# DLRM tower: hot chunks per group 4, 2, 3, 3 in place of 4, 3, 3, 2, with later turns, closer layers and a copy through DRAM

## The chip, the core and the metric

The kernel runs on one core of a Trainium2 chip. The time is the device time of one launch in microseconds (us), and a kernel's time is the median of several runs. TensorE (PE in the profile) multiplies matrices, VectorE (DVE) and ScalarE (ACT) work elementwise, GpSimd (POOL) issues the indirect DMAs that gather table rows, and SyncE (SP) issues the plain DMAs. Each engine works through its own instructions in order and waits on semaphores.

## The reference

2048 samples each have 40 categorical fields. Every field's id picks a row of 32 floats from its table, every pair of fields gets a bilinear product, and the 780 products with 16 dense inputs go through a three-layer perceptron:

```python
e = jnp.stack([tbl_0[ids[:, 0]], ..., tbl_39[ids[:, 39]]], axis=1)      # 2048 x 40 x 32
i, j = np.triu_indices(40, k=1)
z = jnp.einsum('bke,kef,bkf->bk', e[:, i], W, e[:, j])                  # W is 780 x 32 x 32
h = jnp.concatenate([z, dense_ctx], axis=1)                             # 796 columns
h = jnp.maximum(h @ W_top1 + b_top1, 0.0)                               # 512
h = jnp.maximum(h @ W_top2 + b_top2, 0.0)                               # 256
y = h @ W_top3
```

Tables have 1000, 1250, 12500 or 125000 rows. All is float32.

## The kernel before

**Groups, chunks, quads.** The batch is cut into 4 groups of 512 samples. The 40 fields are put in order of table size and cut into 10 chunks of 4 fields; a chunk of a group is a 128 x 512 tile of `e_t` (4 fields times 32 elements by samples). A quad takes two chunks and forms 16 of the field pairs: TensorE multiplies one chunk by the weights (`multiply`, line 1022, or 1016 for the few diagonal quads) into PSUM (`u_ps`), VectorE multiplies that by the other chunk (line 873, two instructions of 1.2 us), and TensorE sums the products over the 32 elements (`add`, line 1034). There are 50 quads in a group, 200 in all, numbered here as group:quad. Quads need their chunks in a fixed order: chunk 3 from quad 4 of its group, chunk 4 from quad 8, chunk 5 from 12, chunk 6 from 18, chunk 7 from 24, chunk 8 from 32, chunk 9 from 40.

**Two ways to get a chunk.** A *gathered* chunk is fetched by 16 indirect DMAs of GpSimd (line 652), 128 rows each, in the order of `GATHER_LIST` into a ring of 5 slots (`rows`), and then turned by VectorE with a transpose of 0.70 us (`turn_rows`, line 839), which waits for the rows. GpSimd goes on to a slot again when its chunk is turned. Gathers are numbered from 0 here. A *hot* chunk has only small tables, which lie in SBUF: in 8 or 10 slices of 125 table rows, a one-hot matrix is built from the ids and multiplied by the table slice on TensorE (line 958, 12 matmuls a slice; slices 8 and 9 of chunk 3 have one field and 3 matmuls), and ScalarE copies the sum out (line 674). One-hot matrices are built by VectorE (line 823, 0.74 us) or, for those that `on_act` names, by ScalarE (lines 739 and 742, 3.9 us together). `HOT` says how many of chunks 0, 2, 3, 4 are hot in each group: 4, 3, 3, 2. Hot steps are named (h, slice), with h counting the hot chunks from 0 in order of groups.

**The order is written out by hand.** `SIDE[n]` lists what is done beside quad n: turns (on VectorE, behind the products of the quad), hot slices, and steps of the perceptron of the group before (layer 1: 7 tiles for each of 4 output blocks; layer 2: 4 tiles for each of 2; layer 3), all of which TensorE runs between its quads. `place(g, q, steps)` puts steps at a quad, and `place_pairs(g, first, pairs, steps)` spreads steps evenly over so many pairs of quads; pair p is quads 2p+1 and 2p+2. Side steps share one PSUM bank (`shared_ps`), and each user waits until the one before was copied out (`s_drained`).

**The rest.** Of the seventh tile of z only 8 rows in each 32 are used. `spread_rest` (line 576) copies them four times into the slot `SPREAD_SLOT` with 16 small DMAs of SyncE, so that they can be used on any rows of TensorE's array; their first reader is quad 6 of the next group (line 1004).

Of the kernel before, what the change touches and what calls it, by code (L numbers as in the profile page):

```python
# [5 lines left out]
F32 = mybir.dt.float32  # L6
# [20 lines left out]

HOT = [4, 3, 3, 2]  # L30
# [258 lines left out]
place(0, 3, hot_chunk(0, 3)[:2])  # L289
place(0, 5, hot_chunk(0, 3)[2:6])  # L290
place(0, 7, hot_chunk(0, 3)[6:])
place_pairs(0, 4, 5, hot_chunk(1, 0))
place_pairs(0, 9, 4, hot_chunk(1, 1))
place_pairs(0, 13, 5, hot_chunk(1, 2))
place_pairs(0, 18, 2, early_steps(0, 2))
place_pairs(0, 21, 3, early_steps(0, 3))
for _c, _q in [(5, 10), (6, 16), (7, 22), (8, 30), (9, 38)]:
# [13 lines left out]

place_pairs(2, 0, 3, layer1_steps(1, 0))
place_pairs(2, 3, 3, layer1_steps(1, 1))
place_pairs(2, 6, 3, hot_chunk(3, 0))
place_pairs(2, 9, 3, layer1_steps(1, 2))
place_pairs(2, 12, 3, layer1_steps(1, 3))
place_pairs(2, 15, 2, layer2_steps(1, 0))
place_pairs(2, 17, 2, layer2_steps(1, 1))
place_pairs(2, 19, 1, [("layer3", 1)])
place_pairs(2, 20, 5, hot_chunk(3, 1))  # L320

place_pairs(3, 0, 3, layer1_steps(2, 0))
place_pairs(3, 3, 3, layer1_steps(2, 1))
# [8 lines left out]
for _g in range(1, GROUPS):  # L332
    place(_g - 1, 46, turn(_g, 1))
    if HOT[_g] < 3:
        place(_g, 0, turn(_g, 3))
    for _c, _q in [(4, 4), (5, 9), (6, 15), (7, 21), (8, 29), (9, 38)]:
        place(_g, _q, turn(_g, _c))


# [59 lines left out]
    return use("hot", HOT_LIST.index((g, HOT_IDS.index(c))))  # L399


def dlrm_kernel(nc, tables, hot_tables, ids, ids_hot, ids_first, ids_half, dense_t, w_int, w1, w1_rest, w1_last, b1, w2,
                b2, w3, out):
    with ExitStack() as ctx:
        def sb(name, shape, dt=F32):
# [140 lines left out]
        @block.sync  # L546
        def _(sp):
            def spread_ids(h):

                sp.wait_ge(s_hot, builds(slice_no(h - IDH_SLOTS + 1, 0), False))  # L550
                if builds(slice_no(h - IDH_SLOTS + 1, 0), True) > 0:
                    sp.wait_ge(s_hot_act, builds(slice_no(h - IDH_SLOTS + 1, 0), True))
                sp.dma_start(idh[:, h % IDH_SLOTS, :, :].rearrange("p f b -> p (f b)"),
                             ids_half[h:h + 1, :].to_broadcast([P, FPC * B])).then_inc(s_idh[h % IDH_SLOTS], 16)

            def table(c):
                first, last = table_at(c, 0) * E, table_at(c + 1, 0) * E
                sp.dma_start(words(c, stage(c)), hot_tables[:, first:last]).then_inc(s_tab[c], 16)

            def second_half_of_first_table():  # L560
                cols = slice(table_at(0, FPC // 2) * E, table_at(1, 0) * E)
                sp.dma_start(z_flat[:, stage_at + cols.start:stage_at + cols.stop], hot_tables[:, cols]).then_inc(
                    s_tab[0], 16)

            def w_piece(i):
                cols = slice(W_PIECES[i] * P, W_PIECES[i + 1] * P)
                sp.dma_start(w_sb[:, cols], w_int[:, cols]).then_inc(s_w[i], 16)

            def dense(g, t):
                sp.wait_ge(s_z_out, g * Z_TILES + z_order(t) + 1)  # L570
                for i, (tile, row) in enumerate(DENSE_RUNS):
                    if tile == t:
                        sp.dma_start(z_t[row:row + 2, z_slot(g, t), :],
                                     dense_t[2 * i:2 * i + 2, g * B:(g + 1) * B]).then_inc(s_dense[t], 16)

            def spread_rest(g):
                sp.wait_ge(s_dense[REST_TILE], 16 * sum(tile == REST_TILE for tile, _ in DENSE_RUNS) * (g + 1))
                if g >= 1:

                    sp.wait_ge(s_filled, max(use("layer1", g - 1, m) for m in range(N_M1)) + 1)  # L580
                for r in range(FPC):
                    for u in range(FPC):
                        sp.dma_start(z_t[E * r + REST * u:E * r + REST * u + REST, SPREAD_SLOT, :],
                                     z_t[E * u:E * u + REST, REST_SLOT, :]).then_inc(s_rest, 16)

            def result(g):
                sp.wait_ge(s_drained, use("layer3", g) + 1)
                sp.dma_start(out[ROW_TILES * g:ROW_TILES * g + ROW_TILES, :], y_sb[0:P:E, :]).then_inc(s_out, 16)

            sp.dma_start(ids_sb[:, 0:IDS_AT + BLOCKS], ids[:, 0:IDS_AT + BLOCKS]).then_inc(s_ids, 16)  # L590
            second_half_of_first_table()
            sp.dma_start(ids_sb[:, IDS_AT + BLOCKS:], ids[:, IDS_AT + BLOCKS:]).then_inc(s_ids_rest, 16)
            table(1)
# [24 lines left out]
            sp.dma_start(w3_sb[:], w3).then_inc(s_mlp_w, 16)
            sp.dma_start(b1_sb[:], b1).then_inc(s_mlp_w, 16)
            sp.dma_start(b2_sb[:], b2).then_inc(s_mlp_w, 16)  # L620
            for g in range(GROUPS):
                spreads = [h for h in range(IDH_SLOTS, len(HOT_LIST)) if HOT_LIST[h - IDH_SLOTS][0] == g + 1]
                for t in DENSE_TILES[:2]:
                    dense(g, t)
                for h in spreads[:1]:
                    spread_ids(h)
                for t in DENSE_TILES[2:]:
                    dense(g, t)
                for h in spreads[1:]:
# [28 lines left out]
        def _(act):  # L658
# [39 lines left out]
            def z_out(n):  # L698
                g, q = divmod(n, N_QUADS)
                if q in TILE_ENDS:  # L700
                    act.wait_ge(s_added, n + 1)
                    if q == TILE_ENDS[REST_TILE] and g == 0:

                        act.wait_ge(s_lo, LATE_CHUNK)
                    if q == TILE_ENDS[REST_TILE] and g >= 1:

                        act.wait_ge(s_rest, 16 * FPC * FPC * g)
                    act.copy(z_t[:, z_slot(g, TILE_ENDS.index(q)), :], z_ps[:]).then_inc(s_z_out, 1)  # L708

            act.dma_start(first_ids, ids_first).then_inc(s_first_ids, 16)  # L710
# [181 lines left out]
        def _(pe):  # L892
# [97 lines left out]
            def multiply(n):  # L990
# [200 lines left out]
```

## Time and profile before

| | us |
|---|---|
| median of 3 runs | 646.42 |
| lowest, highest | 643.82, 646.5 |
| the profiled execution, its own time | 645.0 |
| span of the profiled execution | 643.2 |
| TensorE busy, VectorE busy, GpSimd busy | 610.9, 549.6, 441.5 |

The mean granted clock of TensorE over the span was 0.994. Times in the trace are counted from the start of the span. The products of group 0 start at 30.1 us, those of group 1 at 178.4, group 2 at 324.4 and group 3 at 475.3; the last product ends at 625.1, and the tail of the perceptron takes the rest.

### The profile page before, as it was taken

The numbers are of one execution on the slowest core, as the hardware profiler recorded it, in microseconds if no ns is written. First come the engines' busy times: TensorE is split into PE (matmuls) and PEld (weight loads), VectorE is DVE, ScalarE is ACT, GpSimd is POOL, SyncE is SP. The second block draws the span as 40 slices with busy tenths as digits, with TensorE's granted clock in tenths as the row PEclk, the third lists the DMA queues.
The fourth block names the chain that finished last, engine by engine and source line by source line (L and its number), as shares of the span: only waits on it lengthen the run. The fifth ranks groups of instructions, "written<-read, shape, count | busy, mean of one in ns | idle before, by whom it ended". The sixth has DMA issues, their size and how long they took to land.

```text
span 643.2 us, 13763 instructions
## 1 busy us (share of the span) xinstructions
PE 610.9 (95%) x6028; PEld 168.3 (26%) x6028; DVE 549.6 (85%) x531; ACT 147.8 (23%) x134; POOL 441.5 (69%) x455
## 2 busy tenths in 40 slices
PE   8879999999999999999989999999999998999998
PEld 4323222222222222222222222222222222222222
DVE  7998999989888998899968998888998887788761
ACT  5583666600005501640010000000000000100003
POOL 6777777777777777777777777777777777770000
PEclk9989999999999999999989999999999999999999
DMA  6516200120000010010110000001100000000000
GB/s 208 177 47 227 80 19 13 46 64 14 14 16 14 14 47 15 15 46 12 47 32 14 14 14 14 16 14 21 23 14 15 14 14 15 15 17 17 1 2 1
DMA packets 19996, 22.92 MB, mean 36 GB/s; under 512 B 8776, under 2 KB 16664, under 8 KB 19680
## 3 DMA queue, kind: packets, MB, share of 16 engines
q1 hardware_dynamic: 5440, 14.40, 6.7%
q0 software_dynamic: 14336, 7.37, 6.6%
q8 instruction: 47, 0.77, 0.5%
q10 hardware_dynamic: 160, 0.28, 0.1%
q14 instruction: 13, 0.11, 0.0%
HBM read 20.91 MB, written 0.06 MB: 33 GB/s over the span
## 4 chain that ended last, share of the span: by engine, by line
POOL 64%; issue 20%; PE 15%; DMA 1%; DVE 0%; ACT 0%; DVEq 0%
POOL rows L652 64%; PE u_ps L1022 4%; PE z_ps L1034 4%; PE shared_ps L924 3%; PE shared_ps L930 1%; PE u_ps L930 1%; PE u_ps L924 1%; DMA rows<-tables,ids_sb 0%; DVE prod L873 0%; DMA prod<-ids_first 0%; PE u_ps L1016 0%; PE u_ps L1073 0%; PE shared_ps L1007 0%; ACT h_sb L778 0%; PE shared_ps L938 0%
## 5 line engine op out<-in xcount | busy, mean ns | idle before, releaser
L652 POOL DMA_INDIRECT rows<-tables,ids_sb x448 | 440.7, 984 | 137.8 <-issue 136.2
L873 DVE TENSOR_TENSOR prod<-u_ps,e_t 128x1024 f32<-128x1024 f32 x400 | 470.5, 1218 | 70.9 <-PE u_ps L1022 43.1
L1022 PE MATMUL u_ps<-e_t,w_sb 32*128 32x512 f32 x1440 | 205.8, 641 | 20.7 <-DVE prod L873 16.6
L1034 PE MATMUL z_ps<-prod,ones 128*32 128x512 f32 x1600 | 194.6, 603 | 0.0
L1022 PEld LDWEIGHTS u_ps<-e_t,w_sb 32*128 32x128 f32 x1440 | 56.8, 183 | 158.3 <-DVE prod L873 128.1
L924 PE MATMUL shared_ps<-z_t,w_sb 128*32 128x512 f32 x728 | 87.6, 598 | 0.0
L1034 PEld LDWEIGHTS z_ps<-prod,ones 128*32 128x32 f32 x1600 | 41.7, 109 | 138.0 <-DVE prod L873 72.4
L958 PE MATMUL shared_ps<-onehot,tab 125*32 125x512 bf16 x1074 | 68.3, 381 | 4.2 <-DVE onehot L823 3.3
L823 DVE TENSOR_SCALAR onehot<-idh,row_no 125x2048 bf16<-125x2048 f16 (+1 forms) x80 | 56.4, 729 | 0.0
L708 ACT COPY z_t<-z_ps 128x512 f32<-128x512 f32 x28 | 16.4, 586 | 168.7 <-PE z_ps L1034 168.7
L739 ACT ACTIVATE far<-idh,row_no 125x2048 f16<-125x2048 f16 (+1 forms) x24 | 46.8, 1948 | 14.8 <-PE shared_ps L958 13.9
L742 ACT ACTIVATE onehot<-far 125x2048 bf16<-125x2048 f16 (+1 forms) x24 | 44.6, 1858 | 0.8
L958 PEld LDWEIGHTS shared_ps<-onehot,tab 125*32 125x32 bf16 x1074 | 26.0, 96 | 56.0 <-issue 25.7
L924 PEld LDWEIGHTS shared_ps<-z_t,w_sb 128*32 128x32 f32 x728 | 19.2, 109 | 61.7 <-issue 58.1
L666 ACT ACTIVATE h_sb<-shared_ps,b_sb 128x512 f32<-128x512 f32 x10 | 6.9, 686 | 91.6 <-PE shared_ps L1007 66.7
L674 ACT COPY e_t<-shared_ps 128x512 f32<-128x512 f32 x12 | 7.0, 584 | 86.5 <-PE shared_ps L958 86.5
L930 PE MATMUL shared_ps<-h_sb,w_sb 128*32 128x512 f32 x192 | 23.1, 598 | 1.2 <-ACT h_sb L662 1.2
L1016 PE MATMUL u_ps<-e_t,w_sb 32*32 32x512 f32 x568 | 22.9, 599 | 1.2 <-DVE prod L873 1.1
L839 DVE STREAM_TRANSPOSE e_t<-rows 128x512 f32<-128x512 f32 x28 | 19.6, 701 | 2.3 <-DMA rows<-tables,ids_sb 2.3
L677 ACT COPY h_sb<-shared_ps 128x512 f32<-128x512 f32 x5 | 2.9, 586 | 53.0 <-PE shared_ps L924 53.0
L683 ACT ACTIVATE h_sb<-shared_ps,b_sb 128x512 f32<-128x512 f32 x6 | 4.1, 688 | 38.0 <-PE shared_ps L930 38.0
L1007 PE MATMUL shared_ps<-z_t,w_rest_sb 32*32 32x512 f32 x72 | 9.5, 599 | 0.2 <-issue 0.2
(56 smaller groups left out, 100.3 us busy)
## 6 DMA issues: line engine op xcount, KB each, us to landing
rows<-tables,ids_sb POOLq DMA_INDIRECT x448
idh<-ids_half SPq DMA_DIRECT2D x10, 512.0 KB
w_sb<-w SPq DMA_DIRECT2D x1, 1536.0 KB
w_sb<-w_int SPq DMA_DIRECT2D x1, 1152.0 KB, 8.7
z_t<-z_t SPq DMA_DIRECT2D x64, 16.0 KB
w_sb<-w_int SPq DMA_DIRECT2D x1, 896.0 KB, 6.0
w_sb<-hot_tables SPq DMA_DIRECT2D x1, 640.0 KB, 7.5
w_sb<-w_int SPq DMA_DIRECT2D x1, 640.0 KB, 4.1
```

The costliest lines, as they stand in the source:

```text
L652: pool.indirect_dma_start(out=rows[:, slot, t, :], out_offset=None, in_=tables, in_offset=bass.IndirectOffsetOnAxis(ap=ids_sb[:, at:at + 1 ...
L739: act.activation(far[:HOT_P, f:, :], idh[:HOT_P, h % IDH_SLOTS, f:, :], ACT.Abs, bias=row_no[:HOT_P, kk:kk + 1], scale=-1.0).then_inc(s_ne ...
L742: act.activation(onehot[:HOT_P, n % OH_SLOTS, f:, :], far[:HOT_P, f:, :], ACT.Relu, bias=1.0, scale=-1.0).then_inc(s_hot_act, 1)
L823: dve.tensor_scalar(onehot[:HOT_P, n % OH_SLOTS, f:, :], idh[:HOT_P, h % IDH_SLOTS, f:, :], row_no[:HOT_P, kk:kk + 1], None, ALU.is_equal) ...
L839: dve.transpose(e_t[:, e_slot(g, c), :], rows[:, slot, :, :].rearrange("p t e -> p (t e)")).then_inc(s_turned, 1)
L873: dve.tensor_tensor(prod[:, n % PROD_SLOTS, 2 * half:2 * half + 2, :], u_ps[:, bank:bank + 2, :], e_i, ALU.mult).then_inc(s_prod, 1)
L924: mm = pe.matmul(ps[at:at + E, :], w1_sb[:, t, m * P + at:m * P + at + E], z_t[:, z_slot(g, t), :], start=start, stop=stop)
L930: mm = pe.matmul(ps[at:at + E, :], w2_sb[:, k, m * P + at:m * P + at + E], h1_sb[:, k, :], start=(k == 0), stop=(k == N_M1 - 1))
L958: mm = pe.matmul(shared_ps[E * f:E * f + E, :], parts(c, part)[:, at:at + E], onehot[:HOT_P, n % OH_SLOTS, f, :], start=(kk == 0 and part ...
L1016: mm = pe.matmul(u_ps[E * s:E * s + E, half_banks(n, unit), :], w_sb[E * r:E * r + E, q * P + E * s:q * P + E * s + E], e_t[E * r:E * r + ...
L1022: mm = pe.matmul(u_ps[:, half_banks(n, r), :], w_sb[E * r:E * r + E, q * P:(q + 1) * P], e_t[E * r:E * r + E, e_slot(g, QUADS[q][0]), :], ...
L1034: mm = pe.matmul(z_ps[E * unit:E * unit + E, :], ones[:, E - FPC - FPC * pos:2 * E - FPC - FPC * pos], prod[:, n % PROD_SLOTS, unit, :], s ...
```

## The change

`HOT` becomes 4, 2, 3, 3: chunk 3 of group 1 is gathered and not hot, chunk 3 of group 3 is hot and not gathered. The count of gathers (28 chunks, 448 DMAs) and that of slices (104) stay. Every gather from group 1 chunk 4 to group 2 chunk 9 stands one place later in the list. In group 0, the slices for group 1 (now 16, they were 26) lie over pairs 4 to 17, one or two in a pair. In group 2, 26 slices for group 3 stand where 16 stood, so layers 1 and 2 of group 1 lie over 6 pairs where they lay over 10. Turns stand 1 or 2 quads later. `ACT_LAST` moves from (8, 7) to (11, 7), so 36 one-hot matrices are built by ScalarE and 68 by VectorE, where it was 24 and 80. The rest goes out to a DRAM tensor `z_rest` in one DMA, and comes back in 4 DMAs once the first has landed.

```diff
-HOT = [4, 3, 3, 2]
+HOT = [4, 2, 3, 3]
...
-ACT_FIRST, ACT_LAST = (4, 3), (8, 7)
+ACT_FIRST, ACT_LAST = (4, 3), (11, 7)
...
-place_pairs(0, 4, 5, hot_chunk(1, 0))
-place_pairs(0, 9, 4, hot_chunk(1, 1))
-place_pairs(0, 13, 5, hot_chunk(1, 2))
+place_pairs(0, 4, 7, hot_chunk(1, 0))
+place_pairs(0, 11, 7, hot_chunk(1, 1))
...
-place_pairs(2, 6, 3, hot_chunk(3, 0))
-place_pairs(2, 9, 3, layer1_steps(1, 2))
-place_pairs(2, 12, 3, layer1_steps(1, 3))
-place_pairs(2, 15, 2, layer2_steps(1, 0))
-place_pairs(2, 17, 2, layer2_steps(1, 1))
-place_pairs(2, 19, 1, [("layer3", 1)])
-place_pairs(2, 20, 5, hot_chunk(3, 1))
+place_pairs(2, 6, 4, hot_chunk(3, 0))
+place_pairs(2, 10, 2, layer1_steps(1, 2))
+place_pairs(2, 12, 2, layer1_steps(1, 3))
+place_pairs(2, 14, 1, layer2_steps(1, 0))
+place_pairs(2, 15, 1, layer2_steps(1, 1))
+place_pairs(2, 16, 1, [("layer3", 1)])
+place_pairs(2, 17, 4, hot_chunk(3, 1))
+place_pairs(2, 21, 4, hot_chunk(3, 2))
...
-    for _c, _q in [(4, 4), (5, 9), (6, 15), (7, 21), (8, 29), (9, 38)]:
+    for _c, _q in [(4, 6), (5, 10), (6, 16), (7, 22), (8, 30), (9, 38)]:
...
+                sp.dma_start(z_rest, z_t[:, REST_SLOT, :]).then_inc(s_rest_out, 16)
+                sp.wait_ge(s_rest_out, 16 * (g + 1))
+                rows_of = z_rest.rearrange("(u k) b -> u k b", u=FPC)[:, 0:REST, :]
                 for r in range(FPC):
-                    for u in range(FPC):
-                        sp.dma_start(z_t[E * r + REST * u:E * r + REST * u + REST, SPREAD_SLOT, :],
-                                     z_t[E * u:E * u + REST, REST_SLOT, :]).then_inc(s_rest, 16)
+                    sp.dma_start(z_t[E * r:E * r + E, SPREAD_SLOT, :], rows_of).then_inc(s_rest, 16)
```

VectorE in the first half of group 1, before. Each transpose is a turn; the first row is that of gather 7 (group 1 chunk 4, at quad 4), then come those of gather 8 (chunk 5, quad 9) and gather 9 (chunk 6, quad 15). Two products are one quad.

```order
L839 STREAM_TRANSPOSE e_t<-rows 128x512
L873 TENSOR_TENSOR prod<-u_ps,e_t 128x1024 x10
L839 STREAM_TRANSPOSE e_t<-rows 128x512
L873 TENSOR_TENSOR prod<-u_ps,e_t 128x1024 x2
L823 TENSOR_SCALAR onehot<-idh,row_no 125x2048
L873 TENSOR_TENSOR prod<-u_ps,e_t 128x1024 x4
L823 TENSOR_SCALAR onehot<-idh,row_no 125x2048
L873 TENSOR_TENSOR prod<-u_ps,e_t 128x1024 x4
L823 TENSOR_SCALAR onehot<-idh,row_no 125x2048
L873 TENSOR_TENSOR prod<-u_ps,e_t 128x1024 x2
L839 STREAM_TRANSPOSE e_t<-rows 128x512
```

The same stretch of VectorE in the change, from the turn at quad 0:

```order
L841 STREAM_TRANSPOSE e_t<-rows 128x512
L875 TENSOR_TENSOR prod<-u_ps,e_t 128x1024 x12
L841 STREAM_TRANSPOSE e_t<-rows 128x512
L875 TENSOR_TENSOR prod<-u_ps,e_t 128x1024 x8
L841 STREAM_TRANSPOSE e_t<-rows 128x512
L825 TENSOR_SCALAR onehot<-idh,row_no 125x2048
L875 TENSOR_TENSOR prod<-u_ps,e_t 128x1024 x4
L825 TENSOR_SCALAR onehot<-idh,row_no 125x2048
L875 TENSOR_TENSOR prod<-u_ps,e_t 128x1024 x4
L825 TENSOR_SCALAR onehot<-idh,row_no 125x2048
L875 TENSOR_TENSOR prod<-u_ps,e_t 128x1024 x4
L841 STREAM_TRANSPOSE e_t<-rows 128x512
```

The turns are now those of gather 7 (chunk 3, quad 0), gather 8 (chunk 4, quad 6), gather 9 (chunk 5, quad 10) and gather 10 (chunk 6, quad 16): the fourth waits for the eleventh chunk that GpSimd fetches, where chunk 6 was the tenth.

TensorE in group 2, before, from the layer-1 tiles of pair 10 on (8 matmuls of line 924 are two tiles) to those of pair 12:

```order
L924 MATMUL shared_ps<-z_t,w_sb 32x512 x8
L1022 MATMUL u_ps<-e_t,w_sb 128x512 x4
L1034 MATMUL z_ps<-prod,ones 32x512 x8
L1022 MATMUL u_ps<-e_t,w_sb 128x512 x4
L924 MATMUL shared_ps<-z_t,w_sb 32x512 x8
L1007 MATMUL shared_ps<-z_t,w_rest_sb 32x512 x4
L1016 MATMUL u_ps<-e_t,w_sb 32x512 x12
L1034 MATMUL z_ps<-prod,ones 32x512 x8
L1022 MATMUL u_ps<-e_t,w_sb 128x512 x4
L924 MATMUL shared_ps<-z_t,w_sb 32x512 x12
```

The same pairs in the change:

```order
L926 MATMUL shared_ps<-z_t,w_sb 32x512 x12
L1024 MATMUL u_ps<-e_t,w_sb 128x512 x4
L1036 MATMUL z_ps<-prod,ones 32x512 x8
L1024 MATMUL u_ps<-e_t,w_sb 128x512 x4
L926 MATMUL shared_ps<-z_t,w_sb 32x512 x12
L1009 MATMUL shared_ps<-z_t,w_rest_sb 32x512 x4
L1018 MATMUL u_ps<-e_t,w_sb 32x512 x12
L1036 MATMUL z_ps<-prod,ones 32x512 x8
L1024 MATMUL u_ps<-e_t,w_sb 128x512 x4
L926 MATMUL shared_ps<-z_t,w_sb 32x512 x16
```

Three, three and four tiles stand where two, two and three stood; pair 13 has three, and pairs 14 and 15 have the four layer-2 tiles of one block each.

## Rows read from the trace of the kernel before

**Rows 1.** The page: busy time by engine, and the last chain by engine.

```profile
PE 610.9 (95%) x6028; PEld 168.3 (26%) x6028; DVE 549.6 (85%) x531; ACT 147.8 (23%) x134; POOL 441.5 (69%) x455
...
POOL 64%; issue 20%; PE 15%; DMA 1%; DVE 0%; ACT 0%; DVEq 0%
```

**Rows 2.** Source view of the gathers: ns min/median/max, starts; idle before them.

```profile
L652 POOL DMA_INDIRECT rows<-tables,ids_sb x448: 940/945/1477, 3.2 to 579.2; - x150
...
  issue: 136.2, 447
```

**Rows 3.** Windows, gathers alone: stretch, GpSimd busy (count), clock, DMA share, GB/s.

```profile
0.00:230.50 230.50, 173.90 (x176) 0.99 0.23 69
0.00:250.50 250.50, 188.98 (x192) 0.99 0.22 65
...
0.00:540.20 540.20, 410.48 (x416) 0.99 0.16 41
```

**Rows 4.** Timeline of VectorE, group 3: start, us, engine, line, operation, count, [idle before].

```profile
542.21 0.71 DVE L839 STREAM_TRANSPOSE e_t<-rows 128x512 f32<-128x512 f32 x1 [2.35 <-DMA rows<-tables,ids_sb]
```

**Rows 5.** Timeline of TensorE behind two of its waits.

```profile
40.76 1.14 PE L1022 MATMUL u_ps<-e_t,w_sb 32*128 32x512 f32 x8 [3.44 <-DVE prod L873]
...
544.09 1.14 PE L1022 MATMUL u_ps<-e_t,w_sb 32*128 32x512 f32 x8 [1.87 <-DVE prod L873]
```

**Rows 6.** Timeline of VectorE in group 0 (the first record of a pair).

```profile
96.97 4.84 DVE L873 TENSOR_TENSOR prod<-u_ps,e_t 128x1024 f32<-128x1024 f32 x4
...
102.97 2.35 DVE L873 TENSOR_TENSOR prod<-u_ps,e_t 128x1024 f32<-128x1024 f32 x2
...
136.38 4.84 DVE L873 TENSOR_TENSOR prod<-u_ps,e_t 128x1024 f32<-128x1024 f32 x4 [0.57 <-PE u_ps L1022]
...
141.80 2.36 DVE L873 TENSOR_TENSOR prod<-u_ps,e_t 128x1024 f32<-128x1024 f32 x2 [0.57 <-PE u_ps L1022]
...
153.50 7.33 DVE L873 TENSOR_TENSOR prod<-u_ps,e_t 128x1024 f32<-128x1024 f32 x6 [0.51 <-PE u_ps L1022]
```

**Rows 7.** Timeline of VectorE in group 1: quads 11, 17, then 22 with 23.

```profile
210.22 2.35 DVE L873 TENSOR_TENSOR prod<-u_ps,e_t 128x1024 f32<-128x1024 f32 x2
...
227.73 2.35 DVE L873 TENSOR_TENSOR prod<-u_ps,e_t 128x1024 f32<-128x1024 f32 x2
...
242.11 4.83 DVE L873 TENSOR_TENSOR prod<-u_ps,e_t 128x1024 f32<-128x1024 f32 x4
```

**Rows 8.** Timeline of VectorE, end of group 1: pairs 19, 21, 22, 24, group 2's first.

```profile
292.03 2.35 DVE L873 TENSOR_TENSOR prod<-u_ps,e_t 128x1024 f32<-128x1024 f32 x2
...
303.94 2.34 DVE L873 TENSOR_TENSOR prod<-u_ps,e_t 128x1024 f32<-128x1024 f32 x2
...
309.78 2.34 DVE L873 TENSOR_TENSOR prod<-u_ps,e_t 128x1024 f32<-128x1024 f32 x2
...
321.70 2.36 DVE L873 TENSOR_TENSOR prod<-u_ps,e_t 128x1024 f32<-128x1024 f32 x2 [1.01 <-PE u_ps L1016]
...
329.48 1.23 DVE L873 TENSOR_TENSOR prod<-u_ps,e_t 128x1024 f32<-128x1024 f32 x1 [2.68 <-remote]
```

**Rows 9.** Timeline of VectorE, group 2: pairs 4, 6, 12, 13, group 3's first.

```profile
354.26 2.35 DVE L873 TENSOR_TENSOR prod<-u_ps,e_t 128x1024 f32<-128x1024 f32 x2
...
366.76 2.34 DVE L873 TENSOR_TENSOR prod<-u_ps,e_t 128x1024 f32<-128x1024 f32 x2
...
401.67 2.36 DVE L873 TENSOR_TENSOR prod<-u_ps,e_t 128x1024 f32<-128x1024 f32 x2 [0.39 <-PE u_ps L1022]
...
408.38 2.36 DVE L873 TENSOR_TENSOR prod<-u_ps,e_t 128x1024 f32<-128x1024 f32 x2 [0.57 <-PE u_ps L1022]
...
478.25 1.23 DVE L873 TENSOR_TENSOR prod<-u_ps,e_t 128x1024 f32<-128x1024 f32 x1
```

**Rows 10.** Windows, all engines: stretch, busy (count) of PE, PEld, DVE, ACT, POOL, clock, DMA.

```profile
332.10:335.50 3.40, 3.40 (x20) 0.56 (x12) 2.36 (x2) 0.02 (x1) 2.48 (x4) 0.50 0.07 14
```

**Rows 11.** Timeline of TensorE: first reader of group 1's rest, in group 2.

```profile
344.19 0.63 PE L1007 MATMUL shared_ps<-z_t,w_rest_sb 32*32 32x512 f32 x4
```

More of the change, by code:

```diff
@@ L399, in hot_use_of, with dlrm_kernel @@
     return use("hot", HOT_LIST.index((g, HOT_IDS.index(c))))
-def dlrm_kernel(nc, tables, hot_tables, ids, ids_hot, ids_first, ids_half, dense_t, w_int, w1, w1_rest, w1_last, b1, w2,
+def dlrm_kernel(nc, tables, hot_tables, ids, ids_hot, ids_first, ids_half, z_rest, dense_t, w_int, w1, w1_rest, w1_last, b1, w2,
                 b2, w3, out):
@@ L514, in dlrm_kernel @@
         s_rest = sem("s_rest")
+        s_rest_out = sem("s_rest_out")
         s_rows = [sem(f"s_rows{i}") for i in range(GATHER_SLOTS)]
@@ L705, in z_out @@
                     if q == TILE_ENDS[REST_TILE] and g >= 1:
-                        act.wait_ge(s_rest, 16 * FPC * FPC * g)
+                        act.wait_ge(s_rest, 16 * FPC * g)
                     act.copy(z_t[:, z_slot(g, TILE_ENDS.index(q)), :], z_ps[:]).then_inc(s_z_out, 1)
@@ L914, in layer1 @@
                     assert m == N_M1 - 1 and g < LAST
-                    pe.wait_ge(s_rest, 16 * FPC * FPC * (g + 1))
+                    pe.wait_ge(s_rest, 16 * FPC * (g + 1))
                     for at in range(0, P, E):
@@ L1003, in multiply @@
                 if n in RESTS:
-                    pe.wait_ge(s_rest, 16 * FPC * FPC * (RESTS[n][0] + 1))
+                    pe.wait_ge(s_rest, 16 * FPC * (RESTS[n][0] + 1))
                     for r in range(FPC):
@@ L1069, in _ @@
             add(ALL_QUADS - 1)
-            pe.wait_ge(s_rest, 16 * FPC * FPC * GROUPS)
+            pe.wait_ge(s_rest, 16 * FPC * GROUPS)
             for m in range(N_M1):
@@ L1185 @@
     ids_half = nc.dram_tensor("ids_half", (len(HOT_LIST), FPC * B), FP16).ap()
+    z_rest = nc.dram_tensor("z_rest", (P, B), F32).ap()
     y = nc.dram_tensor("y", (GROUPS * ROW_TILES, P), F32, kind="ExternalOutput").ap()
-    dlrm_kernel(nc, ap["tables"], ap["hot_tables"], ap["ids"], ap["ids_hot"], ap["ids_first"], ids_half, ap["dense_t"], ap["w_int"],
+    dlrm_kernel(nc, ap["tables"], ap["hot_tables"], ap["ids"], ap["ids_hot"], ap["ids_first"], ids_half, z_rest, ap["dense_t"], ap["w_int"],
                 ap["w1"], ap["w1_rest"], ap["w1_last"], ap["b1"], ap["w2"], ap["b2"], ap["w3"], y)
```

## The prediction

> **What bounds the kernel now.** The page comes first: TensorE is busy for 610.9 of 643.2 us, VectorE for 549.6, yet the chain that ended last lies for 64% on GpSimd [rows 1]. So there are two candidates, and the question is where the gathers touch the rest. The source view of the gathers shows that GpSimd never waits for a slot: 447 pauses sum to 136.2 us, 0.3 us each, from 3.2 to 579.2 us [rows 2]. It delivers at a fixed beat, whatever the others do. The windows of its line give the beat: 176 gathers have begun by 230.5 us and 192 by 250.5, so 1.25 us a gather and 20.0 us a chunk [rows 3]. When is a chunk ready to be turned? Gather 25's last DMA ends at about 540.1 (416 begun by 540.2, [rows 3]), and its turn, the only one that waits for rows, starts at 542.21 [rows 4]: 2.1 us later. So gather 10 is ready at 232.5 and gather 11 at 252.5; gather 9, some 20.9 us before gather 10, at 211.6.
>
> Everything else is the pace of the pairs of quads, read from the starts of VectorE's products. Pairs with two perceptron tiles take 5.85 us; with three, 6.71 (401.67 to 408.38, [rows 9]), so a tile more is 0.86. Pairs with two hot slices take 5.42 without a turn (136.38 to 141.80) and 6.00 with a turn and a build (96.97 to 102.97), and three quads without any side work 7.33 in a row, about 4.95 a pair [rows 6]. Three slices in a pair take 5.84 (303.94 to 309.78, [rows 8]). In most pairs TensorE is the bound, and the gathers touch it once, for 1.87 us of idle TensorE [rows 5].
>
> **The change, part by part.** I follow one number, how much later (+) or earlier (-) than before a quad is.
>
> *Group 0.* Ten slices leave. TensorE saves some 7 us of matmuls, but at one slice a pair VectorE's two quads (4.84 with 0.6 for an odd build) set the pace: pairs of 5.42 become 5.0 where no build is left, which is about 8 of 14 pairs: -3.3 us at quad 1:0. Bounds: 0, and -7.
>
> *Group 1, where the gathers begin to gate.* Chunk 3 of group 1 is gather 7, needed from quad 4 and turned behind quad 0. Ready at about 171.5, it meets that turn at about 175, and costs nothing. But it pushes every later chunk back by a beat. Chunk 5 is now gather 9 where it was 8, chunk 6 is gather 10 and chunk 7 is gather 11. Five builds fewer on VectorE so far lengthen fewer gathers: over the run the gathers took 576.0 us where 447 x 1.25 is 558.8, which is 17 us over 80 builds, 0.2 each [rows 2, 3]. So the ready times are 1.1 us earlier: 210.5, 231.4, 251.4. A turn takes 0.65 before the next product.
> - Quad 11 started at 210.22 [rows 7]; it would be free at 206.9, and starts at 210.5 + 0.65 = 211.1: +0.9.
> - Quad 17 was at 227.73; it would be free at 228.6, and starts at 232.05: +4.3.
> - Quad 23 was at 242.11 + 2.42 = 244.5; it would be free at 248.8, and starts at 252.05: +7.5.
> - Chunk 8 (gather 12) is ready at about 271.7 and its turn, behind quad 30, comes at about 277: no wait.
>
> Six quads take 17.5 us and a beat takes 20, so the lateness is what matters, and what was saved in group 0 doesn't count. TensorE does the side steps of pair 11 while VectorE waits, as at 542 us, where 2.35 us of wait on VectorE left 1.87 of idle TensorE [rows 4, 5]: 0.5 comes back. **+7.0.** Bounds: had no build touched GpSimd, gather 11 would be ready at 3.2 + 240 + 2.1 = 245.3, which gives +0.9; without the gain of the five builds it is +8.1.
>
> *Rest of group 1.* Chunk 3 of group 2 is built half on ScalarE now. Pairs 19 to 23 took 29.67 us (292.03 to 321.70, [rows 8]), bound by VectorE's builds; they become 5.42 + 5.42 + 5.84 + 6.00 + 5.84 = 28.5: **-1.1.**
>
> *Group 2.* From pair 6 to the end it took 111.5 us (366.76 to 478.25, [rows 9]). Now: pairs 6 to 9, two slices each, one turn, 3 x 5.42 + 6.00 = 22.3; pairs 10 to 13 with 3, 3, 4, 3 tiles, 3 x 6.71 + 7.57 = 27.7; pairs 14 and 15 with four tiles, 2 x 7.57 = 15.1; layer 3, 5.4; pairs 17 to 20, 22.3; pairs 21 to 24 with ten slices, 5.84 + 6.00 + 5.84 + 5.84 = 23.5. Sum 116.3: +4.8. Pairs 4 and 5 took 12.5 (354.26 to 366.76) with four builds and become 2 x 5.85: -0.8. Together **+4.0.** Layers closer together cost no more by themselves, since each tile is 0.86 wherever it stands; they make room for the slices. The ten new slices cost less than their 7 us because builds move to ScalarE. That is its bound from above: +7; from below, +2, if TensorE's record of 0.0 idle in such pairs hides slack.
>
> *Gathers in group 2* are a beat later too. The tightest is chunk 7, gather 18: it is ready at 3.2 + 19 x 20.0 + 2.1 and 0.2 for each of 58 builds, at about 397, and quad 22 ends at about 401 (pair 11 ended 5.85 before 401.67, [rows 9], and is 5 to 6 later). Slack of 4 us, so this is a second gate: it holds the sum near +4 should the first cost nothing.
>
> *Group 3.* Gather 25 is again chunk 7, and everything else comes 8 us later, so the wait at 542 us goes: **-1.9** [rows 5]. Its turn of chunk 3 leaves too, under cover of TensorE. What is late next is nothing: the last gathers are ready before.
>
> *The rest through DRAM.* SyncE issues 5 DMAs for 16, with one wait between. Behind that wait on SyncE stand the next group's dense rows and ids. The rest of group 1 is issued by about 321.7 [rows 8] and first read at 344.19 [rows 11]: 22 us for two landings. A gather lands in 2.1 us; even four times that for each would fit. 0, and +0.2 at most; with the cover gone it would be the second landing, some 2 us a group.
>
> *Sum:* 7.0 - 1.1 + 4.0 - 1.9 = +8.0. On the profiled execution (645.0) this is 653.0, on the median (646.42) 654.4; I take **653.7**.
>
> A rule on the gathers: they slow under builds only, by the sum above. The Trainium skill, page GPSIMD Engine Reference, section 1 (Specifications), says that GpSimd shares its SBUF interfaces with VectorE, and that instructions in a 2-port mode or with two SBUF inputs contend. By that rule the 12 builds that leave VectorE help GpSimd, as they do above; the products read one operand from PSUM and should cost nothing, and the beat of 1.25 us under continuous products [rows 3, 7] agrees.
>
> **The rivals.**
> - *Clock (12%).* TensorE idles three times in group 1. After 3.44 us of idle at 40.76 [rows 5], and once more at 332 us [rows 10], the granted clock fell to 0.50 (1.2 GHz) for 3.4 us, in which TensorE does 1.7 us less work; after 1.87 us at 544 it stayed. What falls ahead of a gate is swallowed by it, what falls after quad 23 counts: +1.7 to +3.4, 655.5 to 657. The Trainium skill, page TensorE: Matmul & The Clock Gate, Part 1, says that idleness takes the clock to half and activity brings it back; that would do just this here.
> - *ScalarE blocks the shared bank (8%).* In group 2 it builds 12 matrices of 3.9 us, in a row with copies for which TensorE waits. Against it: in group 1 the same pattern ran at 5.4 to 6.0 a pair. For it: layer 2 now ends in every pair. Half a build in six places is +10, a few give +3 to +6: 657 to 660.
> - *The gate costs less (12%).* Gathers come earlier than I read, or quads run slower in group 0. By the bounds above, the first gate's share is +0.9 to +5, the second holds some: 648.5 to 651.5.
> - *The other side (6%).* Gathers don't gate at all, since they have 3 us slack or more: then -3.3 - 1.1 + 4.0 - 1.9 = -2.3. With it the wait of 2.68 us on VectorE before 329.48 [rows 8] and the half clock behind it, about 3.8 in all, might fall elsewhere: 640.5 to 644.5. It decides at 244 us: gather 11 would have to be ready by then, 1.3 us before even undisturbed GpSimd can do it.
>
> **How the numbers follow.** The forecast has 62%, 651.5 to 655.5. The range takes in the cheap gate from its lower end and the clock: 648.5 to 658.5. 0.5% is about what can be told from no change, so the borders are 643.2 and 649.7. Slower: forecast, clock, ScalarE and over half of the cheap gate, 89%. Faster: most of the other side, 4%. Same: 7%.
>
> **What would show it.** In the changed trace three turns in group 1 wait for rows, at about 210, 231 and 251 us, and the turn at 542 doesn't; group 1's products start at about 175, group 2's 5 to 6 us later than before, group 3's about 10; the last product ends near 633. Wrong would be turns in group 1 without waits, a gather beat other than 20 us, pairs 14 and 15 of group 2 over 8 us, or TensorE waiting for the rest at quad 6 of a group.

## The result, and the profile after

| | before | after |
|---|---|---|
| median of 7 runs, us | 646.42 | 650.25 |
| lowest, highest | 643.82, 646.88 | 649.9, 652.83 |
| profiled execution, its own time | 645.0 | 650.25 |
| span of the profiled execution | 643.2 | 648.4 |

The change makes the kernel slower by 0.7%: the ratio is 1.007, with a 95% interval of 1.0053 to 1.0087, so the loss is small and clear of the noise. That is 4.5 us by the ratio, 3.8 between the medians and 5.25 between the profiled executions. The prediction had +8.0, and 653.7 us.

The page of after: busy time, the granted clock in 40 slices, the last chain by engine, and the groups of the one-hot builds and the turns on VectorE (busy, mean ns of one, idle before and what ended it).

```profile
PE 614.7 (95%) x6028; PEld 169.8 (26%) x6028; DVE 543.2 (84%) x519; ACT 193.9 (30%) x158; POOL 434.8 (67%) x455
...
PEclk9979999999999979999999999999999999999999
...
PE 28%; DVE 1%; ACT 0%; issue 0%
...
L825 DVE TENSOR_SCALAR onehot<-idh,row_no 125x2048 bf16<-125x2048 f16 (+1 forms) x68 | 47.7, 730 | 0.0
...
L841 DVE STREAM_TRANSPOSE e_t<-rows 128x512 f32<-128x512 f32 x28 | 19.7, 702 | 4.2 <-DMA rows<-tables,ids_sb 4.2
```

Against [rows 1] GpSimd no longer stands in the chain that ended last. The chain goes back only some 30% of the span, so it can't say what came before. The turns still wait 4.2 us for rows. Where they do is on VectorE's timeline (start, us, engine, line, operation, count, [idle before]): the turns at quads 10, 16 and 22 of group 1, each with the first product behind it, and then the starts that answer to [rows 8] and [rows 9].

```profile
209.29 0.71 DVE L841 STREAM_TRANSPOSE e_t<-rows 128x512 f32<-128x512 f32 x1 [0.18 <-DMA rows<-tables,ids_sb]
...
210.55 2.35 DVE L875 TENSOR_TENSOR prod<-u_ps,e_t 128x1024 f32<-128x1024 f32 x2
...
230.30 0.71 DVE L841 STREAM_TRANSPOSE e_t<-rows 128x512 f32<-128x512 f32 x1 [3.85 <-DMA rows<-tables,ids_sb]
...
231.71 2.34 DVE L875 TENSOR_TENSOR prod<-u_ps,e_t 128x1024 f32<-128x1024 f32 x2
...
239.43 4.85 DVE L875 TENSOR_TENSOR prod<-u_ps,e_t 128x1024 f32<-128x1024 f32 x4 [1.81 <-PE u_ps L1024]
...
250.28 0.71 DVE L841 STREAM_TRANSPOSE e_t<-rows 128x512 f32<-128x512 f32 x1 [0.16 <-DMA rows<-tables,ids_sb]
250.92 2.31 DVE L875 TENSOR_TENSOR prod<-u_ps,e_t 128x1024 f32<-128x1024 f32 x2
...
327.50 2.36 DVE L875 TENSOR_TENSOR prod<-u_ps,e_t 128x1024 f32<-128x1024 f32 x2 [0.91 <-PE u_ps L1018]
...
333.27 2.35 DVE L875 TENSOR_TENSOR prod<-u_ps,e_t 128x1024 f32<-128x1024 f32 x2 [0.68 <-PE u_ps L1018]
...
368.61 3.71 DVE L875 TENSOR_TENSOR prod<-u_ps,e_t 128x1024 f32<-128x1024 f32 x3
...
485.41 2.36 DVE L875 TENSOR_TENSOR prod<-u_ps,e_t 128x1024 f32<-128x1024 f32 x2 [0.53 <-PE u_ps L1018]
...
549.90 0.70 DVE L841 STREAM_TRANSPOSE e_t<-rows 128x512 f32<-128x512 f32 x1
```

The gate of group 1 is there: three turns wait for rows, 4.19 us in all, and the turn of gather 25, which waited 2.35 us at 542.21 [rows 4], doesn't wait at 549.90. Read as lateness against before, quad by quad, it is:

| the start of | before | after | later by |
|---|---|---|---|
| quad 1:11 | 210.22 | 210.55 | 0.3 |
| quad 1:17 | 227.73 | 231.71 | 4.0 |
| quad 1:23 | 244.58 | 250.92 | 6.3 |
| pair 24 of group 1 | 321.70 | 327.50 | 5.8 |
| quad 2:1 | 329.48 | 333.27 | 3.8 |
| quad 2:3 | 336.64 | 338.87 | 2.2 |
| pair 6 of group 2 | 366.76 | 368.61 | 1.9 |
| quad 3:1 | 478.25 | 485.41 | 7.2 |
| end of the span | 643.2 | 648.4 | 5.2 |

6.3 us come at the gate, as forecast. Between 321.70 and 336.64 us, where the prediction booked nothing, 3.6 us go again, 2.0 up to quad 2:1 and 1.6 behind it. TensorE shows what a long wait does to its clock: its timeline behind quad 1:17, and a window over the stretch behind it (busy of PE, PEld, DVE, ACT, POOL, granted clock, DMA share, GB/s).

```profile
226.88 1.48 PE L960 MATMUL shared_ps<-onehot,tab 125*32 125x512 bf16 x24
233.06 2.09 PE L1024 MATMUL u_ps<-e_t,w_sb 32*128 32x512 f32 x8 [4.70 <-DVE prod L875]
```

```profile
230.90:237.70 6.80, 4.64 (x24) 1.14 (x24) 5.50 (x6) 0.00 (x0) 5.18 (x6) 0.50 0.30 89
```

TensorE is idle for 4.70 us up to 233.06. Within that wait, at 230.9, the granted clock falls to half (1.2 GHz), and it stays there for 6.8 us; 8 matmuls take 2.09 us where they take 1.14. The wait of 1.81 us at 239.43 is its echo. It costs little at the end, since gather 11 decides when quad 1:23 starts: the executions of after with a mean clock of 0.989 (this one) took 650.25 to 650.7 us, and those with 0.995 took 649.9.

SyncE's own timeline, first of before, then of after, shows the copy of group 1's rest.

```profile
319.57 11.15 SPq L583 DMA_DIRECT2D z_t<-z_t  x16
```

```profile
322.50 0.39 SPq L582 DMA_DIRECT2D z_rest<-z_t  x1
326.40 2.56 SPq L586 DMA_DIRECT2D z_t<-z_rest  x4
```

16 DMAs from SBUF to SBUF take 11.15 us to issue, 0.7 each. VectorE's wait of 2.68 us "<-remote" before 329.48 [rows 8] lies in that stretch; "remote" means that the profile found no instruction that ended the wait. In after there is no such wait, nor a half clock at 332 us [rows 10].

### The profile page after: what moved, and what is told of

Same layout as the page of the kernel before. It is cut to its first block and busy times, and to the rows that moved or that the text cites. A ratio compares the mean times of both kernels' runs of the same rounds, so it can differ in the third digit from the quotient of the medians.

```text
span 648.4 us, 13755 instructions
## 1 busy us (share of the span) xinstructions
PE 614.7 (95%) x6028; PEld 169.8 (26%) x6028; DVE 543.2 (84%) x519; ACT 193.9 (30%) x158; POOL 434.8 (67%) x455
## 5 line engine op out<-in xcount | busy, mean ns | idle before, releaser
L654 POOL DMA_INDIRECT rows<-tables,ids_sb x448 | 434.0, 969 | 138.0 <-issue 136.0
L741 ACT ACTIVATE far<-idh,row_no 125x2048 f16<-125x2048 f16 (+1 forms) x36 | 70.8, 1965 | 22.8 <-PE shared_ps L960 21.8
L744 ACT ACTIVATE onehot<-far 125x2048 bf16<-125x2048 f16 (+1 forms) x36 | 67.5, 1875 | 1.1
L825 DVE TENSOR_SCALAR onehot<-idh,row_no 125x2048 bf16<-125x2048 f16 (+1 forms) x68 | 47.7, 730 | 0.0
```

What stands on the lines that cost most here:

```text
L654: pool.indirect_dma_start(out=rows[:, slot, t, :], out_offset=None, in_=tables, in_offset=bass.IndirectOffsetOnAxis(ap=ids_sb[:, at:at + 1 ...
L741: act.activation(far[:HOT_P, f:, :], idh[:HOT_P, h % IDH_SLOTS, f:, :], ACT.Abs, bias=row_no[:HOT_P, kk:kk + 1], scale=-1.0).then_inc(s_ne ...
L744: act.activation(onehot[:HOT_P, n % OH_SLOTS, f:, :], far[:HOT_P, f:, :], ACT.Relu, bias=1.0, scale=-1.0).then_inc(s_hot_act, 1)
L825: dve.tensor_scalar(onehot[:HOT_P, n % OH_SLOTS, f:, :], idh[:HOT_P, h % IDH_SLOTS, f:, :], row_no[:HOT_P, kk:kk + 1], None, ALU.is_equal) ...
```

## The experiments

Twelve kernels ran. The kernel before ran beside each set and had 646.45 us beside the x runs, 646.55 beside the y runs and 645.3 beside the z runs; a ratio is to the before of its own set. Gains and losses below are worked out from the ratios, times 646 us. By the intervals each is good to 1 or 1.5 us.

| run | us | ratio | 95% interval |
|---|---|---|---|
| x1_rest_dram | 645.76 | 0.9993 | 0.9979 to 1.0006 |
| x2_act | 640.47 | 0.9909 | 0.9887 to 0.9931 |
| x3_after_short8 | 643.02 | 0.995 | 0.9932 to 0.9968 |
| x4_before_short8 | 640.22 | 0.9914 | 0.989 to 0.9938 |
| y1_after_short3 | 646.75 | 1.0009 | 0.9995 to 1.0023 |
| y2_before_rest_early | 646.25 | 0.9996 | 0.9979 to 1.0013 |
| y3_before_act_dram | 639.17 | 0.9899 | 0.9877 to 0.9922 |
| y4_hot_4323 | 646.26 | 0.9999 | 0.9983 to 1.0014 |
| z1_before_act_dram_turns | 638.36 | 0.9886 | 0.9869 to 0.9904 |
| z2_after_rest_sbuf | 651.1 | 1.0094 | 1.0077 to 1.011 |
| z3_after_act_8_7 | 653.71 | 1.0127 | 1.011 to 1.0144 |
| z4_before_turns | 642.35 | 0.9953 | 0.9937 to 0.9969 |

### What the gathers cost, in after and in before

Three runs leave out the first indirect DMAs of gather 5, eight of them in after (x3) and in before (x4), three in after (y1). Everything behind comes 10 or 3.75 us sooner on GpSimd.

```diff
+SHORT = {5: 8}
...
-                for t in range(BLOCKS):
+                for t in range(SHORT.get(k, 0), BLOCKS):
```

x3_after_short8:

> The changed kernel, but 8 of the 16 DMAs of gather 5 (group 0, chunk 9) are left out, so 128 x 8 of its rows are stale and every later gather comes 10 us sooner. Theory of the gate: the waits for rows of group 1 vanish, quad 23 of group 1 starts near 244.5 as in the kernel before (250.9 in the changed one), and the time falls by 6 to 7 us, to 643.5 to 644.5. Rival, the loss lies in the new order of group 2: the time stays at 650 but for 1 us.

x4_before_short8:

> The kernel before with the same 8 DMAs of gather 5 left out. Theory of the gate: there is only one wait for rows in it, at 542 us, so it falls by 1.9 us, to 644.5. If it falls by 4 us or more, GpSimd held it in a way that the waits for rows do not show.

y1_after_short3:

> The changed kernel with 3 (not 8) of the DMAs of gather 5 left out, so every later gather comes 3.7 us sooner; part of the rows of one chunk is stale. Theory of the gate: gather 10's wait of 3.85 us all but goes and with it TensorE's half clock of 2.2 us; what is left is gather 11's turn, ready at 246.6 in place of 250.3, so the time falls by about 3.7 us (one for one with the gathers), to 646.5. Rival, only the half clock costs: it falls by 2 us, or by the full 7 us that 8 DMAs gave.

No turn waits for rows in x3 or x4. After falls by 7.8 us (1.007 to 0.995), more than the 6.3 of its gate. Before falls by 5.6, where its one visible wait at 542 us is worth 1.9. In x4 quad 2:1 starts at 327.25 and not at 329.48, and quad 3:13, ahead of the gate at 542, comes 3.5 us earlier than in before (509.80 for 513.25). Of these 3.5, 0.9 are there by quad 1:11, 1.3 come with a shorter wait ahead of quad 2:1, and 1.4 as the clock is full there; they are not all the gathers' doing. But x1 and y2 below show that before can't keep such a lead: it gives it back at 542. With the gathers out of the way after stands 2.3 us above before, which is hardly told, since the two intervals (0.9932 to 0.9968, 0.989 to 0.9938) just overlap. In y1 the last gate moves by what GpSimd saves. VectorE's timeline of y1:

```profile
246.63 0.71 DVE L843 STREAM_TRANSPOSE e_t<-rows 128x512 f32<-128x512 f32 x1 [2.36 <-DMA rows<-tables,ids_sb]
```

This turn stood at 250.28: 3.65 us for 3 DMAs of 1.25, and 3.9 of them in the time (1.007 to 1.0009). Group 1's gate is on the critical path, one for one.

### The copy of the rest

x1 is before with the copy through DRAM alone (the last part of the diff). y2 is before with the 16 DMAs of group 1 issued earlier, ahead of the ids and the result:

```diff
+                if g == 1:
+                    spread_rest(g)
                 for h in spreads[1:]:
...
-                spread_rest(g)
+                if g != 1:
+                    spread_rest(g)
```

x1_rest_dram:

> The kernel before with one part of the change: the rest goes through DRAM (5 DMAs of SyncE in place of 16). Forecast's theory: it costs and gives nothing, 646.4 within 1 us, since its first reader comes 11 us or more after it has landed. Rival: the 16 DMAs, issued from 319.6 to 330.7 us, caused the 2.68 us for which VectorE waited before 329.48, and the half clock behind it; then that wait is gone here, group 2 starts up to 3.6 us earlier, and the time is 643 to 644.

y2_before_rest_early:

> The kernel before, but group 1's rest (16 DMAs) is issued ahead of the ids for group 3 and the result of group 0, so at about 286 us and not from 319.6 to 330.7. If VectorE's wait of 2.3 to 2.7 us at about 329 us comes from these DMAs being issued just then, it is gone, group 2's pair 1 starts at 333 to 335 and not at 336.6. If it is there still, it is not the issuing. Either way the turns at 502, 522 and 542 us wait for rows, and the time stays at 645 to 646.5.

z2 is after with the 16 DMAs put back:

> The changed kernel with the rest copied by the 16 DMAs of before. Theory: they are issued from about 322 to 333 us, VectorE waits for some 2.3 us at the start of group 2 again, with or without the half clock behind it, and since no turn waits for rows later in this kernel nothing gives it back: slower by 2 to 3.6 us, 652 to 654. Rival: the wait depends on the place to the microsecond and doesn't appear: 650.3.

In x1 the "remote" wait and the half clock at 332 are gone; in y2 the wait is gone too, with the same 16 DMAs, only issued earlier. In z2 it is back. VectorE's timeline of z2:

```profile
334.96 1.23 DVE L874 TENSOR_TENSOR prod<-u_ps,e_t 128x1024 f32<-128x1024 f32 x1 [2.40 <-remote]
```

VectorE waits ahead of quad 2:1 in each of the five kernels that issue the 16 DMAs at that point, but not equally: 2.68, 2.30 and 2.40 us "<-remote" in before, x2 and z2, and 1.34 us in x4 and z4, where TensorE is named as the releaser. In the nine others it is at most 0.76, in after 0.68. From the start of pair 24 of group 1 to quad 2:1 the five take 6.4 to 7.8 us, and the nine 5.6 to 5.9. So the wait comes with these DMAs and their moment, and costs 0.6 to 2.2 us. How they hold VectorE is open. The half clock behind it is a thing apart: of the five only before has it, and in before it is not in every execution (in 23 of 60 others the mean clock was 0.997 or more, and that has room for one stretch of 3.4 us at half, where the profiled one, at 0.994, has two; one had 1.0, and so none). But the time of x1 and y2 is that of before, and VectorE's timeline says why, first in x1, then in y2:

```profile
542.28 0.71 DVE L841 STREAM_TRANSPOSE e_t<-rows 128x512 f32<-128x512 f32 x1 [2.92 <-DMA rows<-tables,ids_sb]
```

```profile
542.05 0.71 DVE L842 STREAM_TRANSPOSE e_t<-rows 128x512 f32<-128x512 f32 x1 [2.85 <-DMA rows<-tables,ids_sb]
```

The turn starts when it started before, 542.21 [rows 4], and only waits longer. (It was 502 and 522 us, one and two chunks earlier, that began to wait as well.) In after nothing gates behind 251 us, and there the copy counts: z2 is 0.24% above after, 1.6 us. The two intervals overlap, so this rests on the trace too, where quad 2:1 stands 1.7 us later (333.27 to 334.96).

### Builds on ScalarE

x2 is before with this one line, z3 is after without it:

```diff
-ACT_FIRST, ACT_LAST = (4, 3), (8, 7)
+ACT_FIRST, ACT_LAST = (4, 3), (11, 7)
```

x2_act:

> The kernel before with ACT_LAST at (11, 7) alone: 12 one-hot builds go from VectorE to ScalarE. Theory: pairs 19 to 23 of group 1 and 4, 19 and 22 of group 2 get back to TensorE's pace (2 to 3 us), and the gathers end 2 to 3 us sooner, so the wait for rows at 542 us (1.9 us of TensorE) stays or shrinks by what is left: 642 to 644.5. Rival, ScalarE blocks the shared bank: 646 or more.

z3_after_act_8_7:

> The changed kernel with ACT_LAST back at (8, 7): chunk 0, 2 and 3 of group 3 have all their one-hot matrices built by VectorE (12 to 14 more in group 2). Theory: pairs with three slices take VectorE 4.8 + 3 x 0.7 = 6.9 us and those with two 6.2, where they took 6.0 and 5.5; the gathers get 5 to 6 us later by group 3, and have 9 us of slack there: slower by 4 to 7 us, 654 to 657. Rival: ScalarE's builds cost as much by holding the shared bank: 650.

x2 moves 13 builds, not the 12 of its expectation. It gains 5.9 us, more than expected, and no turn waits. The source view of its gathers:

```profile
L652 POOL DMA_INDIRECT rows<-tables,ids_sb x448: 940/944/1753, 3.2 to 572.5; - x150
```

The last gather starts at 572.5, where it was 579.2 [rows 2]: 6.7 us for 13 builds fewer on VectorE, 0.5 each. z3, with 13 builds more than after, gives the same 6.5 us the other way (572.6 to 579.2). The 0.2 of the prediction holds as the mean over all 80 builds of before: the gathers are busy for 440.7 us, where 448 of 0.945 are 423.4. So the mean was no price for the builds that moved. The cause is visible in before: GpSimd's timeline, and VectorE's beside it.

```profile
208.42 0.94 POOL L652 DMA_INDIRECT rows<-tables,ids_sb  x1 [0.30 <-issue]
209.67 1.45 POOL L652 DMA_INDIRECT rows<-tables,ids_sb  x1 [0.30 <-issue]
211.43 0.94 POOL L652 DMA_INDIRECT rows<-tables,ids_sb  x1 [0.30 <-issue]
```

```profile
209.56 0.74 DVE L823 TENSOR_SCALAR onehot<-idh,row_no 125x2048 bf16<-125x2048 f16 x1
210.22 2.35 DVE L873 TENSOR_TENSOR prod<-u_ps,e_t 128x1024 f32<-128x1024 f32 x2
```

The gather that lies beside the build takes 0.5 us more; the one beside two products is one of the 0.94. What a build costs depends on when it starts. In before, behind the first 30 us, 26 of the builds of 0.74 us start 0.1 to 0.3 us ahead of a gather, and these gathers take 1.30 to 1.45 us. Builds that start within the first 0.25 us of a gather leave it at 0.95 to 1.09. And where one starts 0.5 to 0.7 us into a gather, it can be the build that is longer: the one at 62.64, 0.52 us behind a gather's start, takes 0.94 us, and the gather stays at 0.95. The Trainium skill, page GPSIMD Engine Reference, section 1 (Specifications), has a contention for VectorE's 2-port modes and for instructions with two SBUF inputs. The trace agrees that a build slows the gather beside it, here by 0.5 us, and products with one operand in PSUM don't; which of the two conditions a build meets no run shows.

z3 is 3.7 us above after. In group 1 its turns wait 1.42, 2.45 and 1.29 us, at 210.78, 230.87 and 251.25. So the last gate is 1.0 later than in after, and the rest is in group 2, where pairs 16 to 23 take 5.77 to 6.44 us with VectorE never idle: the builds are the bound there, as they were in pairs 19 to 23 of group 1.

### Without the move of the hot chunk

y3 is before with the two edits above together; z1 has the later turns as well, so it is the whole change but for `HOT` and the placements that go with it. z4 is before with the later turns alone:

```diff
-    for _c, _q in [(4, 4), (5, 9), (6, 15), (7, 21), (8, 29), (9, 38)]:
+    for _c, _q in [(4, 6), (5, 10), (6, 16), (7, 22), (8, 30), (9, 38)]:
```

y3_before_act_dram:

> The kernel before with two parts of the change, ACT_LAST at (11, 7) and the rest through DRAM, and without the move of the hot chunk. Theory: ACT_LAST alone gave 6.0 us (640.5), with gather 25's turn just not waiting; the 2 to 3.6 us that the DRAM copy gives at 329 us are then mostly swallowed by the turns of gathers 23 to 25, which become the end of the chain: 639 to 640.5. Rival: they add up, 637.

z1_before_act_dram_turns:

> The kernel before with ACT_LAST at (11, 7), the rest through DRAM, and the later turns too: all of the change but the move of the hot chunk. With the first two (639.2) gather 25's turn waited 1.97 us for rows behind quad 21 of group 3. Theory: behind quad 22 it comes 2.9 us later and does not wait, which gives TensorE's 1.5 us back: 637.5 to 638. Rival: a later turn leaves quad 24 too little time and costs as much: 639 or more.

z4_before_turns:

> The kernel before with the later turns alone. Theory: the wait of 2.35 us at 542 us falls by 2.9 us of slack, so it is gone, and no other turn waits: 644 to 645. If the gathers bound the end through more than this one turn, it stays at 646.

z1, at 638.36 us, is the fastest of all, 1.1% under before. Its interval overlaps that of y3, so the turns' share isn't told there, although y3 still has one wait and z1 has none. VectorE's timeline of y3, then of z1:

```profile
536.54 0.71 DVE L841 STREAM_TRANSPOSE e_t<-rows 128x512 f32<-128x512 f32 x1 [1.97 <-DMA rows<-tables,ids_sb]
```

```profile
538.58 0.70 DVE L841 STREAM_TRANSPOSE e_t<-rows 128x512 f32<-128x512 f32 x1
```

z4 shows their share where the gate is tight: 0.5%, 3 us, more than its expectation had. The turn of gather 25 stands behind one more quad, at 541.77 and with no long wait, so a quad's work is done before it. Alone the three parts give 0, 6 and 3 us, together 7.4. By the intervals the 7.4 can't be told from the sum of 9; what the traces show is that the copy alone gives nothing and that the gate at 542 is why.

Between z1 and after lies the move of the chunk alone, with the placements that go with it: 0.9886 to 1.007 is 1.86%, **12 us**. Of the 11.3 us between the two profiled spans 5.5 are there at quad 1:23 (245.44 and 250.92), which is the gate, and some 6 more come in group 2, from quad 2:3 (333.61 and 338.87) to quad 3:1 (474.38 and 485.41), where the ten new slices stand. The prediction never took this sum out.

### Another place for the chunk

y4 is after with the short group third: group 0 as in before, and 8 slices in pairs 17 to 24 of group 1.

```diff
-HOT = [4, 2, 3, 3]
+HOT = [4, 3, 2, 3]
...
-place_pairs(1, 17, 4, hot_chunk(2, 1))
-place_pairs(1, 21, 4, hot_chunk(2, 2))
+place_pairs(1, 17, 8, hot_chunk(2, 1))
```

> The changed kernel with HOT at 4, 3, 2, 3: chunk 3 of group 2 is the one gathered in addition, group 0 has its slices as in the kernel before, and group 2's chunk 2 slices lie over pairs 17 to 24 of group 1. Theory: by the ready times of the changed kernel no turn of group 2 waits by more than 1 us, since its gathers are 2 to 15 us ahead there; the 7 us of the gate in group 1 are not lost: 642 to 644. Rival, the gate moves to group 2 (quads 10 to 22): 647 or more.

It comes to 646.26, 4.6 us under after, and not so low as expected. Group 1 has no gate, but group 2 has one, on VectorE's timeline of y4:

```profile
373.60 0.71 DVE L841 STREAM_TRANSPOSE e_t<-rows 128x512 f32<-128x512 f32 x1 [1.27 <-DMA rows<-tables,ids_sb]
...
393.76 0.71 DVE L841 STREAM_TRANSPOSE e_t<-rows 128x512 f32<-128x512 f32 x1 [1.64 <-DMA rows<-tables,ids_sb]
```

The gate goes where the short group is. With the short group one earlier it costs 4.6 us more (after), with it one later 7.3 less (z1, which also has its other steps placed as before).

## Why the prediction held in part

The sign, the place of the first loss and the range were right: 650.25 lies between 648.5 and 658.5, but below the 651.5 to 655.5 of the forecast's own range, in that of the cheap gate. On the profiled execution the sum was +8.0 and it was +5.25. By its steps:

- **Group 0, -3.3: wrong, -0.5.** Group 1's products start at 177.9 and not at 175 (before 178.4). The step took pairs of one slice at 5.0 us, VectorE's own work. They take what pairs with two slices took, 5.41. VectorE's timeline of after where two such pairs begin, and TensorE's in the first:

```profile
108.47 4.84 DVE L875 TENSOR_TENSOR prod<-u_ps,e_t 128x1024 f32<-128x1024 f32 x4 [0.24 <-PE u_ps L1024]
113.88 2.36 DVE L875 TENSOR_TENSOR prod<-u_ps,e_t 128x1024 f32<-128x1024 f32 x2 [0.57 <-PE u_ps L1024]
```

```profile
109.75 1.14 PE L1024 MATMUL u_ps<-e_t,w_sb 32*128 32x512 f32 x8 [0.59 <-DVE prod L875]
```

  Each waits for the other once a pair, 0.57 and 0.59 us. Here the handoff stayed when work was taken from TensorE. The wait stood in [rows 6] already. The miss cost nothing at the end: group 1's gate absorbs it.
- **The gate, +7.0: right in kind, +6.3.** Quads 11, 17 and 23 were forecast at 211.1, 232.05 and 252.05 (0.5 of that given back) and stand at 210.55, 231.71 and 250.92. Two sizes were off, and both bring the rows sooner. Five builds fewer moved the end of gather 11's last DMA by 1.5 us (GpSimd's timelines: 250.39 in before, 248.86 in after), 0.3 a build, where the prediction had 1.1. And from that end to the turn it was 1.4 us (248.86 to 250.28), not 2.1; the 2.1 of gather 25 was the longest such time in the traces of these kernels, where the other turns that waited had 1.4 to 1.8.
- **Rest of group 1, -1.1: about half, -0.5** (6.3 to 5.8).
- **Group 2, +4.0: +4.9.** Pairs 6 to 24 took 116.8 us (368.61 to 485.41) for 116.3. From quad 2:3, 2.2 late, to pair 6, 1.9 late, only 0.4 of the 0.8 forecast for pairs 4 and 5 came back. Group 3 starts 7.2 us late, not the 10 that the prediction named.
- **Group 3, -1.9: right** (7.2 to 5.2), with no wait at 549.90.
- **The rest through DRAM, 0 (at most +0.2): wrong, and this is the step that made the total too high.** 3.6 us go between 321.70 and 336.64, quad 2:3's start before. The prediction looked only at whether the copy arrives in time. It saw the wait of 2.68 in [rows 8], and the half clock of [rows 10], and put them in a rival as something that "might fall elsewhere". Of the 3.6, 2.0 go up to quad 2:1, which is the wait; with the 16 DMAs back (z2) 1.7 of them return. The other 1.6 go between quads 2:1 and 2:3 and are the half clock, 3.4 us of it. It doesn't return in z2, and the executions of before differ in it, so it is no fixed cost of the DMAs; this part may owe something to which execution was profiled. What sets it off is open.

The sum of the ledger is 6.3 - 0.5 - 3.6 + 4.9 - 1.9 = 5.2. Against the +8.0, the gate is 0.7 under, the rest of group 1 is 0.6 over, group 2 is 0.9 over and the copy 3.6 under: some of the errors cancel, and without that of the copy the forecast would have been 0.8 too low.

The runs show what a ledger of lateness hides. The change has two halves of opposite sign: the copy, the builds and the turns are worth -7.4 us (z1), the move of the hot chunk with its placements +12. The gathers cost before 5.6 us (x4), not 1.9, since the gate at 542 had taken in whatever came early ahead of it. In after they cost 7.8 (x3). So with the gathers gone from both, 2.3 of the 4.5 us are left, which lie in where the work stands; the other 2.2 are the gathers'. An error of 1 us or more on each side may take much of either share.

**The rivals.** *Clock:* it fell to 0.50, for 6.8 us, but ahead of the gate that swallowed it. *ScalarE:* pairs 14 and 15 of group 2 took 15.2 us for the 15.1 of the sum. Pair 14 by itself took 8.32, over the 8 that the prediction had named as a sign of being wrong, and pair 15 took 6.88. But that is by VectorE's starts, with a turn and a build in pair 14; on TensorE the two blocks of layer 2 lie 7.57 apart and no idle stands between them, so no block:

```profile
418.73 3.64 PE L932 MATMUL shared_ps<-h_sb,w_sb 128*32 128x512 f32 x32
...
426.29 3.64 PE L932 MATMUL shared_ps<-h_sb,w_sb 128*32 128x512 f32 x32
```

  *Cheap gate:* its time is the one measured (648.5 to 651.5), but the gate wasn't cheap; the time is there by the copy and the half clock of before. *The other side:* it stated that without a gate after would take 640.5 to 644.5; x3 has no gate and takes 643.02. Its condition, gather 11 ready by 244 us, didn't hold.

## What to carry to other kernels

A stream of fixed beat (here 20 us a chunk on GpSimd) works as a deadline: what is saved ahead of one is lost at it. So a small wait there may stand for more than it shows: the 1.9 us of idle TensorE at 542 went with a gain of 5.6 once the stream was shortened. Work out every deadline, and test a suspected one by shortening the stream in both kernels. When a change has several parts, price them on both sides of the next deadline, and look for a part with the other sign.

## What had not been expected of the hardware

- 16 small DMAs from SBUF to SBUF, 11.1 us to issue, went with a wait of 1.3 to 2.7 us on VectorE in five kernels; with a copy in 5 DMAs, or with the 16 issued earlier, at most 0.76 us were left. The mechanism is open.
- A one-hot build on VectorE makes the gather beside it up to 0.5 us longer, most where it starts just ahead of the gather, and 0.2 in the mean of 80, while products that read PSUM don't: moving 13 builds to ScalarE sped up the gathers by 6.7 us.
- In a wait of 4.70 us TensorE's clock fell to half for 6.8 us, and 8 matmuls took 2.09 us for 1.14. The length of the wait alone does not tell whether the clock falls. It fell behind waits of 1.84 us (before, up to 330.85) and 2.38 us (y2, up to 543.93), and it stayed behind 1.87 us (before, up to 544.09) and 2.44 us (x1, up to 544.16).
